# Cross attention on eight cores: first text projection moved ahead of the value product, its squares summed by GpSimd, rounded copies and residual sums made by GpSimd's DMAs

## The chip, the cores and the metric

The kernel runs on all 8 cores of one Trainium2 chip. Each core works on two of the 16 batches, with no exchange between cores. The metric is the device time of the slowest core in microseconds; a kernel's time is the median of its runs.

## What is computed

For each batch, with x of 512 x 512 (text) and ctx of 512 x 384 (audio), all in float32:

```
text_p  = x @ W_text + b_text            Q = layer_norm(text_p) * g1 + beta1
audio_p = ctx @ W_audio + b_audio        K = layer_norm(audio_p) * g2 + beta2,  V = audio_p
scores  = Q @ K^T / sqrt(512)            alpha = softmax(scores)
hidden  = (alpha @ V) @ W_out + b_out
output  = layer_norm(hidden + x) * g_out + beta_out
```

## The kernel before, in words

Every float32 product is made of three products of rounded parts. An operand is split into a high part (`_hi`, type fp32r, the value rounded) and a low part (`_lo`, what is left), and the product is hi x hi + hi x lo + lo x hi. `cut` in the ScalarE block makes a high part by a copy, `rest` in the VectorE or GpSimd block the low part by a subtraction. A tile of 128 partitions by 512 columns in one of eight PSUM banks (S[0..3], R[0..3]) is the unit of work; "text" and "audio" are the two sides, b is the batch, c or k a chunk of 128.

Five engines run hand-written instruction lists, in order, each held back by semaphores only. SyncE (SP) issues the loads and stores. TensorE (PE) does, in this order: ten warm-up products; the audio projections of both batches (`project_audio`, L280, 72 products); the value product W_audio @ W_out (`wv_product`, L346, 36 products into S[0..2]), by which V never has to be projected; the text projection of batch 0 (`project_text0`, L299, 48 products into R[0..3]) and of batch 1 (`project_text1`, L318, L319, L322 for tile 0, L254 for the others, into S[0..3]); within it `sum_text_squares(0)` (L329), one float32 product of a matrix of ones with the added squares of the first text projection, which sums them over the partitions; the scores of batch 0 (L254); the transposes of the exponentials (`transpose_prob`, L369) with `sum_text_squares(1)` ahead of the last four; the product of probabilities and context (`probs_ctx0_lo_last`, L400, L401, L404, then L254); the output products (L420); and the same for batch 1. The last tile is done in two halves (L475).

The layer norms of Q and K need the sum of squares over the hidden axis, which lies on the partitions. ScalarE squares each tile (L522), VectorE adds the four tiles (`add_square`, L783), and then the sum over partitions is made by GpSimd's `partition_all_reduce` for audio (`sum_audio_squares`, L1021) and by TensorE for text. ScalarE turns the sum into an inverse deviation (`inverse_deviation`, L528 and L531), VectorE multiplies it in (`norm`, L789), ScalarE adds beta and rounds (`normed_hi`, L536), VectorE makes the low part (`normed_lo`, L796). The inverse deviations stand in PSUM banks: R[3] for both text batches, S[3] and R[2] for audio.

For each tile of scores VectorE finds the row maximum (`score_max`, L802, L804), and ScalarE makes exponentials (`exps`, L546). The transposed probabilities are cut by ScalarE (`probs_hi`) and VectorE (`probs_lo`, L740).

Off this line: ScalarE cuts batch 1's x columns (`text1_hi`) and the context rows of each batch (`context_hi`); VectorE makes batch 1's x low parts (`rest_text1`, between the value product's low parts and the first text bias); GpSimd makes the low parts of the context rows (`rest_context_rows`, L1026). `res_part` (L894, L898) multiplies W_out by the audio bias, GpSimd sums that over the partitions, adds b_out (L1057) and adds the row to all eight tiles of x (`add_residual`, L1037). Each list is fixed by hand, so an instruction that waits holds back all behind it on its engine.

Of the kernel before, what the change touches and what calls it, by code (L numbers as in the profile page):

```python
# [14 lines left out]
def cross_attention(nc, x_rows, x_cols, ctx_rows, ctx_cols, w_text, w_audio, w_audio_t, w_out, vectors, b_out,  # L15
# [7 lines left out]
    P = 128  # L23
# [22 lines left out]
    with ctx:  # L46
# [12 lines left out]
        res_sum, res_row = sb("res_sum", [P, H]), sb("res_row", [P, H])  # L59
# [38 lines left out]
        wo_hi, wo_lo = pT_hi, pT_lo  # L98
# [32 lines left out]
        s_b_row, s_rows, s_cols = sem("residual_row_landed"), sem("output_rows_landed"), sem("cols_landed")  # L131
# [18 lines left out]
        s_chi, s_clo = sem("c_hi_made"), sem("c_lo_made")  # L150
        s_xres = sem("x_plus_res")
# [46 lines left out]
        def _(sp):  # L198

            for c in range(KD):  # L200
# [18 lines left out]
            sp.dma_start(res_row[:, :], b_out.rearrange("(a h) -> a h", a=1).partition_broadcast(P)).then_inc(s_b_row, DMA)  # L219
# [24 lines left out]
        def _(pe):  # L244
# [40 lines left out]
            def project_text0(k):  # L285

                for n in range(3):
# [7 lines left out]
                    for c in range(KH):  # L295
                        if k == 0 and n == 0:
                            pe.wait_ge(audio.biased, done(1, KH, c))
                        l, r = tile(c, wt_hi, wt_lo, xT_hi, xT_lo)(k)[n]
                        last = nc.tensor.matmul(R[c][:, :], l, r, start=(k == 0 and n == 0),  # L299
# [4 lines left out]
            def project_text1(c, ks=range(KH), lo_last=False):  # L304

                if c < KD and 0 in ks:
                    pe.wait_ge(s_wvlo, c + 1)
                elif 0 in ks:
                    pe.wait_ge(audio.normed, KH)
# [5 lines left out]
                for k in ks:  # L315
                    pe.wait_ge(s_xThi1, k + 1)
# [8 lines left out]
            def sum_text_squares(b):  # L325

                pe.wait_ge(text.biased, done(b, KH, KH - 1))
                pe.wait_ge(text.added, done(b, KH - 1, KH - 2))
                nc.tensor.matmul(text.stats[b][:, :], ones[:, :], text.squares[:, 0, :], start=True,  # L329
                                 stop=True).then_inc(text.summed, 1)  # L330

            def wv_product(k):

                for n in range(3):
# [7 lines left out]
                    for i in range(KD):  # L342
                        if k == 0 and n == 0:
                            pe.wait_ge(audio.biased, i + 1)
                        l, r = tile(i, waT_hi, waT_lo, wo_hi, wo_lo)(k)[n]
                        last = nc.tensor.matmul(S[i][:, :], l, r, start=(k == 0 and n == 0),  # L346
# [4 lines left out]
            def scores(b, t):  # L351
# [8 lines left out]
                if b == 1 and t < KD:  # L360
                    pe.wait_ge(s_pclo, done(0, KD, t))
                elif b == 0 and t == 2:
                    pe.wait_ge(text.normed, KH)
                elif b == 0 and t == 3:
                    pe.wait_ge(audio.normed, 2 * KH)
# [7 lines left out]
            def transpose_probs0(t):  # L373

                pe.wait_ge(s_exp, t + 1)
                for j in range(T):
                    if t == 0:
                        pe.wait_ge(text.biased, done(1, KH, j))
                    transpose_prob(t, j)
# [69 lines left out]
            sum_text_squares(1)  # L449
# [31 lines left out]
        def _(act):  # L481
# [34 lines left out]
            def text1_hi(c):  # L516
                act.wait_ge(s_xT1[c], DMA)
                cut(xT1_hi[:, c, :], xT1_in[:, c, :], s_xThi1)

# [598 lines left out]
```

## Time and profile before

| | us |
|---|---|
| median of 3 runs | 137.95 (137.75 to 138.82) |
| the profiled execution | 138.85 |
| its span on the slowest core (core 4), first to last instruction | 136.6 |
| spans of the eight cores | 134.7 to 136.6 |
| TensorE busy on core 4 | 128.4 (94%) |
| VectorE, ScalarE, GpSimd busy | 94.6, 86.5, 47.7 |

The time of an execution is that of its slowest core and has some 2 us around the span. TensorE's busy time is modelled at its ends; neighbouring products overlap in the listing, so the distance between two starts is what a product costs.

### The profile page before, as it was taken

Reading aid. Unit: us, or ns where it says so; the run is one execution under the profiler, and the core shown is the slowest. Engines: PE = TensorE matmul, PEld = TensorE weight load, DVE = VectorE, ACT = ScalarE, POOL = GpSimd, SP = SyncE. Lnnn points to the kernel's source line nnn. Section 1 sums busy time; section 2 is a strip of 40 time slices with the busy share of each in tenths; the row PEclk is TensorE's granted clock in tenths of the full one; section 3 lists DMA queues with packets and bytes.
Section 4 is the critical chain, followed back from the end, with each engine's and each line's share of the span. In section 5 each row is a group of like instructions: output and inputs, shape, how many; then the busy total and the mean of one; then the engine's idle time right before and its main releaser. Section 6 shows DMA issues by size and latency. Waiting matters only on the chain.

```text
span 136.6 us, 1538 instructions; the slowest of 8 cores (134.7 to 136.6 us)
## 1 busy us (share of the span) xinstructions
PE 128.4 (94%) x509; PEld 106.5 (78%) x509; DVE 94.6 (69%) x152; ACT 86.5 (63%) x179; POOL 47.7 (35%) x42
## 2 busy tenths in 40 slices
PE   7999999999999999999999799999999999999910
PEld 7988888888888887888887478888888988888900
DVE  0538974989999794797999969798322683224780
ACT  3668718999999691796922847691764603813640
POOL 2001000099000004503999980192094000773610
PEclk9998888888888888888888888888888888888885
DMA  4999999999108000000000296000003000021235
GB/s 119 180 293 298 318 349 343 296 260 260 62 7 300 0 0 5 0 0 0 0 0 0 29 106 254 0 0 0 0 6 148 0 0 5 0 84 70 77 131 102
DMA packets 6631, 14.00 MB, mean 103 GB/s; under 512 B 864, under 2 KB 1632, under 8 KB 6368
## 3 DMA queue, kind: packets, MB, share of 16 engines
q1 hardware_dynamic: 6480, 13.78, 34.8%
q10 hardware_dynamic: 144, 0.13, 0.3%
q8 instruction: 4, 0.07, 0.2%
q14 instruction: 3, 0.02, 0.1%
HBM read 11.81 MB, written 2.10 MB: 102 GB/s over the span
## 4 chain that ended last, share of the span: by engine, by line
PE 85%; DVE 9%; ACT 2%; issue 1%; DVEq 0%; POOL 0%; ACTq 0%; POOLq 0%
PE bank L254 30%; PE bank L280 14%; PE bank L420 12%; PE bank L299 9%; PE bank L346 7%; PE bank L428 3%; DVE q_squares L783 2%; DVE xT_lo L796 2%; DVE s_max L802 2%; PE bank L369 2%; PE bank L475 2%; DVE cT_in L789 1%; PE bank L400 1%; PE bank L404 1%; PE bank L319 1%; PE bank L329 1%
## 5 line engine op out<-in xcount | busy, mean ns | idle before, releaser
L1021 POOL PARTITION_ALL_REDUCE k_squares<-k_squares x2 | 6.5, 3244 | 34.6 <-DVE k_squares L783 34.6
L1026 POOL TENSOR_TENSOR c_lo<-c_in,c_hi 128x384 fp32r<-128x384 f32 x8 | 8.7, 1118 | 14.0 <-issue 7.1
L546 ACT ACTIVATE probs<-bank,s_bias 128x512 f32<-128x512 f32 x8 | 5.5, 686 | 11.4 <-DVE s_bias L804 11.3
L1042 POOL TENSOR_TENSOR y<-y,cT_in 128x512 f32<-128x512 f32 x4 | 5.1, 1282 | 18.5 <-ACT y L576 18.5
L740 DVE TENSOR_TENSOR cT_lo<-bank,cT_hi 128x512 fp32r<-128x512 f32 x6 | 4.1, 691 | 9.2 <-ACT cT_hi L483 9.2
L802 DVE TENSOR_REDUCE s_max<-bank 128x1 f32<-128x512 f32 x8 | 5.5, 687 | 5.7 <-PE bank L254 5.7
L420 PE MATMUL bank<-wv_hi,cT_hi 128*128 128x512 f32 x21 | 9.2, 438 | 0.0
L420 PE MATMUL bank<-wv_hi,cT_lo 128*128 128x512 f32 x21 | 9.1, 433 | 0.0
L420 PE MATMUL bank<-wv_lo,cT_hi 128*128 128x512 f32 x21 | 9.1, 433 | 0.0
L254 PE MATMUL bank<-pT_lo,c_hi 128*128 128x512 f32 x20 | 8.7, 433 | 0.0
L254 PE MATMUL bank<-pT_hi,c_hi 128*128 128x512 f32 x20 | 8.7, 433 | 0.0
L254 PE MATMUL bank<-pT_hi,c_lo 128*128 128x512 f32 x20 | 8.7, 433 | 0.0
L536 ACT ACTIVATE qT_hi<-q_raw,cols 128x512 fp32r<-128x512 f32 x8 | 5.6, 723 | 3.0 <-DVE q_raw L789 3.0
L789 DVE SCALAR_TENSOR_TENSOR q_raw<-q_raw,cols,bank 128x512 f32<-128x512 f32 x8 | 5.6, 740 | 2.3 <-ACT bank L531 2.3
L796 DVE SCALAR_TENSOR_TENSOR qT_lo<-q_raw,cols,qT_hi 128x512 fp32r<-128x512 f32 x8 | 7.1, 921 | 0.0
L254 PE MATMUL bank<-xT_lo,qT_hi 128*128 128x512 f32 x16 | 6.9, 433 | 0.0
L254 PE MATMUL bank<-kT_lo,qT_hi 128*128 128x512 f32 x16 | 6.9, 433 | 0.0
L254 PE MATMUL bank<-kT_hi,qT_lo 128*128 128x512 f32 x16 | 6.9, 433 | 0.0
L254 PE MATMUL bank<-kT_hi,qT_hi 128*128 128x512 f32 x16 | 6.9, 433 | 0.0
L254 PE MATMUL bank<-xT_hi,qT_hi 128*128 128x512 f32 x16 | 6.9, 433 | 0.0
L254 PE MATMUL bank<-xT_hi,qT_lo 128*128 128x512 f32 x16 | 6.9, 433 | 0.0
L1037 POOL TENSOR_TENSOR y<-y,res_row 128x512 f32<-128x512 f32 x4 | 6.6, 1676 | 0.1
(167 smaller groups left out, 381.9 us busy)
## 6 DMA issues: line engine op xcount, KB each, us to landing
c_in<-in_ctx_rows SPq DMA_DIRECT2D x2, 768.0 KB, 7.3
y<-in_w_out SPq DMA_DIRECT2D x4, 256.0 KB, 8.2
q_raw<-in_w_text SPq DMA_DIRECT2D x4, 256.0 KB, 9.6
xT_in<-in_x_cols SPq DMA_DIRECT2D x4, 256.0 KB, 9.6
probs<-in_x_cols SPq DMA_DIRECT2D x4, 256.0 KB, 10.7
y<-in_x_rows SPq DMA_DIRECT2D x1, 1024.0 KB, 9.6
xT_in<-in_x_rows SPq DMA_DIRECT2D x1, 1024.0 KB, 5.9
out_rows<-y SPq DMA_DIRECT2D x4, 256.0 KB, 2.5
```

Source lines behind the costliest of these rows:

```text
L254: last = nc.tensor.matmul(psum, l, r, start=(k == 0 and n == 0), stop=(k == chunks - 1 and n == 2))
L280: last = nc.tensor.matmul(audio.banks[b][c][:, :], l, r, start=(k == 0 and n == 0), stop=(k == KD - 1 and n == 2))
L299: last = nc.tensor.matmul(R[c][:, :], l, r, start=(k == 0 and n == 0), stop=(k == KH - 1 and n == 2))
L346: last = nc.tensor.matmul(S[i][:, :], l, r, start=(k == 0 and n == 0), stop=(k == KH - 1 and n == 2))
L420: last = nc.tensor.matmul(R[t][:, :], l, r, start=(k == 0 and n == 0), stop=(k == KD - 1 and n == 2))
L536: nc.scalar.activation(side.hi[b][c], side.raw[b][c], ACT.Identity, bias=cols[:, side.beta, c:c + 1]).then_inc(side.hi_made, 1)
L789: nc.vector.scalar_tensor_tensor(out=side.raw[b][c], in0=side.raw[b][c], scalar=cols[:, side.g, c:c + 1], in1=side.stats[b][:, :], op0=ALU ...
L796: nc.vector.scalar_tensor_tensor(out=side.lo[b][c], in0=side.raw[b][c], scalar=cols[:, side.beta, c:c + 1], in1=f(side.hi[b][c]), op0=ALU. ...
L802: nc.vector.reduce_max(s_max[:, t:t + 1], scores_bank[b][t][:, :], AX.X).then_inc(s_smax, 1)
L1021: nc.gpsimd.partition_all_reduce(audio.squares[:, 1, :], audio.squares[:, 0, :], P, bass.bass_isa.ReduceOp.add).then_inc(audio.summed, 1)
L1026: nc.gpsimd.tensor_tensor(lo, whole, f(hi), ALU.subtract).then_inc(made, 1)
L1037: nc.gpsimd.tensor_tensor(y[:, t, :], y[:, t, :], res_row[:, :], ALU.add).then_inc(s_xres, 1)
```

## The change

It has these parts.

1. TensorE's order: `project_text0` now comes ahead of `wv_product`. It writes S[0..3] (waiting for audio's batch 0 bias), and `wv_product` writes R[0..2] (waiting for audio's batch 1 bias). SP loads W_text and x columns ahead of the value product's factors. The rounded W_out stands in qT_hi and qT_lo, where batch 1's context columns were, so ScalarE waits for the last audio product ahead of it.
2. `sum_text_squares(0)` is gone from TensorE. GpSimd sums the first text batch's squares as it does audio's (`sum_squares`). The second text batch's sum stays on TensorE.
3. Audio's second inverse deviation stands in S[3], first text's in S[3] too, first audio's and second text's in R[3]. So ScalarE waits for the last text bias ahead of it, and the transposes of tile 0 wait, at j = 3, for the audio norms.
4. The high parts of batch 1's x columns and of the context rows are no longer cut by ScalarE: a DMA that GpSimd issues reads them from HBM again and converts to fp32r. VectorE makes batch 0's context low parts (`context_lo0`) in GpSimd's place; GpSimd keeps batch 1's. `rest_text1` now comes ahead of audio's `normed_lo`.
5. GpSimd's nine additions for the residual are replaced by three accumulating DMAs: b_out onto the summed row, and the row onto each batch's x.
6. The lists of ScalarE and VectorE are ordered anew around this. VectorE's and ScalarE's last audio tile of batch 1 moves behind the probabilities.

```diff
-        wo_hi, wo_lo = pT_hi, pT_lo
+        wo_hi, wo_lo = qT_hi, qT_lo
-                    BETA1, (R, S), (R[3], R[3]))
+                    BETA1, (S, S), (S[3], R[3]))
-                     BETA2, (S, R), (S[3], R[2]))
+                     BETA2, (S, R), (R[3], S[3]))
 @block.sync
+            for c in range(KH):
+                sp.dma_start(wt_in[:, c, :], w_text[c * P:(c + 1) * P, :]).then_inc(s_wt[c], DMA)
+                sp.dma_start(xT_in[:, c, :], x_cols[0, :, c * L:(c + 1) * L]).then_inc(s_xT0[c], DMA)
             for k in range(KH):
                 sp.dma_start(waT_in[:, k, :], w_audio_t[k * P:(k + 1) * P, :]).then_inc(s_waT_in[k], DMA)
                 sp.dma_start(wo_in[:, k, :], w_out[k * P:(k + 1) * P, :]).then_inc(s_wo_in[k], DMA)
-            for c in range(KH):
-                sp.dma_start(wt_in[:, c, :], w_text[c * P:(c + 1) * P, :]).then_inc(s_wt[c], DMA)
-                sp.dma_start(xT_in[:, c, :], x_cols[0, :, c * L:(c + 1) * L]).then_inc(s_xT0[c], DMA)
 @block.tensor
-            wv_product(0)
-            wv_product(1)
-            wv_product(2)
-            wv_product(3)
             for k in range(KH):
                 project_text0(k)
+            for k in range(KH):
+                wv_product(k)
             project_text1(0, lo_last=True)
-            project_text1(1)
-            sum_text_squares(0)
-            project_text1(2)
-            project_text1(3)
+            for c in range(1, KH):
+                project_text1(c)
...
-            sum_text_squares(1)
+            sum_text_squares1()
             transpose_probs0(T - 1)
 @block.scalar
             def inverse_deviation(side, b):
-                sums = audio.squares[:, 1, :] if side is audio else text.stats[b][:, :]
+                sums = text.stats[1][:, :] if side is text and b == 1 else side.squares[:, 1, :]
                 act.wait_ge(side.summed, done(b, 1, 0))
+                if side is audio and b == 0:
+                    act.wait_ge(audio.biased, 2 * KH)
+                elif side is audio:
+                    act.wait_ge(text.biased, 2 * KH)
...
             exps(0, 0)
+            inverse_deviation(audio, 1)
             exps(0, 1)
-            normed_hi(audio, 1, 3)
+            normed_hi(audio, 1, 0)
             exps(0, 2)
+            normed_hi(audio, 1, 1)
+            normed_hi(audio, 1, 2)
             exps(0, 3)
             for j in range(T):
                 probs_hi(0, j)
+            normed_hi(audio, 1, 3)
 @block.vector
+            add_squares(text, 0)
             res_part(KH - 1)
+            for c in range(KH):
+                rest_text1(c)
+            for c in range(2):
+                normed_lo(audio, 0, c)
...
+            normed_lo(text, 0, 3)
             add_squares(audio, 1)
+            context_lo0(0)
+            context_lo0(1)
             add_biases(text, 1)
             add_squares(text, 1, (1,))
             score_max(0, 0)
+            context_lo0(2)
+            context_lo0(3)
+            add_squares(text, 1, (2,))
+            score_max(0, 1)
+            for c in range(2):
                 norm(audio, 1, c)
-            score_max(0, 1)
-            add_squares(text, 1, (2, 3))
             score_max(0, 2)
-            for c in range(2):
-                normed_lo(audio, 1, c)
+            for c in (2, 3):
+                norm(audio, 1, c)
+            add_squares(text, 1, (3,))
+            normed_lo(audio, 1, 0)
             score_max(0, 3)
 @block.gpsimd
+            def context_hi(b):
+
+                if b == 0:
+                    pool.wait_ge(s_wvmm, KD)
+                    pool.wait_ge(s_waTlo, KH)
+                else:
+                    pool.wait_ge(s_pcmm, KD)
+                nc.gpsimd.dma_start(c_hi[:, :, :], ctx_rows[b, :, :].rearrange("p (t d) -> p t d", t=T)).then_inc(s_chi[b], DMA)
+            def finish_residual_row():
+
+                pool.wait_ge(s_ressum, 1)
+                nc.gpsimd.dma_start(res_sum[:, :], b_out.rearrange("(a h) -> a h", a=1).partition_broadcast(P),
+                                    accum_op=ALU.add).then_inc(s_res, DMA)
+            def add_residual(b):
+
                 pool.wait_ge(s_x_in[b], DMA)
+                pool.wait_ge(s_res, DMA)
+                nc.gpsimd.dma_start(y_of[b][:, :, :], res_sum[:, :].rearrange("p (a h) -> p a h", a=1).broadcast_to([P, T, H]),
+                                    accum_op=ALU.add).then_inc(s_xres[b], DMA)
-            sum_audio_squares(0)
+            sum_squares(audio, 0)
+            nc.gpsimd.dma_start(xT1_hi[:, :, :], x_cols[1, :, :].rearrange("p (c l) -> p c l", c=KH)).then_inc(s_xThi1, DMA)
+            sum_squares(text, 0)
             pool.wait_ge(s_resparts, KH)
             nc.gpsimd.partition_all_reduce(res_sum[:, :], res_parts[:, :], P, bass.bass_isa.ReduceOp.add).then_inc(s_ressum, 1)
-            sum_audio_squares(1)
-            rest_context_rows(0)
...
+            context_hi(0)
+            finish_residual_row()
+            add_residual(0)
+            add_residual(1)
+            sum_squares(audio, 1)
+            context_hi(1)
+            rest_context_rows1()
```

## Rows read from the trace of the kernel before

**Rows 1.** Busy us of each engine (instructions), PEclk, DMA share, GB/s, by stretch.
```profile
60.20:72.80 12.60, 12.60 (x49) 10.41 (x48) 11.63 (x18) 8.17 (x17) 9.07 (x8) 0.81 0.00 0
72.80:77.20 4.40, 3.59 (x20) 2.35 (x18) 4.37 (x5) 1.56 (x4) 4.40 (x4) 0.81 0.00 0
...
91.80:111.00 19.20, 19.20 (x83) 16.26 (x82) 10.03 (x22) 9.98 (x22) 6.32 (x6) 0.81 0.07 27
```

**Rows 2.** The chain that ended last, in order of time: start us, us, what.
```profile
5.63 19.03 PE bank L280 x72
24.66 9.45 PE bank L346 x36
34.11 12.60 PE bank L299 x48
...
53.02 1.05 PE bank L329 x2
```

**Rows 3.** TensorE's timeline: start us, us, line, op, out<-in, count, idle before.
```profile
72.80 1.75 PE L369 MATMUL bank<-ident,probs 128*128 128x128 f32 x12
74.37 1.23 PE L329 MATMUL bank<-q_squares,ones 128*128 128x512 f32 x2
76.03 0.75 PE L369 MATMUL bank<-ident,probs 128*128 128x128 f32 x4 [0.42 <-ACT probs L546]
77.16 0.52 PE L400 MATMUL bank<-pT_hi,c_hi 128*128 128x512 f32 x1 [0.38 <-ACT pT_hi L483]
...
79.35 1.43 PE L404 MATMUL bank<-pT_lo,c_hi 128*128 128x512 f32 x4
80.61 0.43 PE L254 MATMUL bank<-pT_hi,c_hi 128*128 128x512 f32 x1
```

**Rows 4.** VectorE's timeline, 62 to 80 us.
```profile
62.52 0.69 DVE L783 TENSOR_TENSOR q_squares<-q_squares 128x512 f32<-128x512 f32 x1 [0.42 <-ACT q_squares L522]
...
67.78 3.21 DVE L783 TENSOR_TENSOR q_squares<-q_squares 128x512 f32<-128x512 f32 x2
...
71.69 2.67 DVE L796 SCALAR_TENSOR_TENSOR xT_lo<-cT_in,cols,xT_hi 128x512 fp32r<-128x512 f32 x2
74.29 0.68 DVE L802 TENSOR_REDUCE s_max<-bank 128x1 f32<-128x512 f32 x1
...
75.96 1.75 DVE L796 SCALAR_TENSOR_TENSOR xT_lo<-k_last,cols,xT_hi 128x512 fp32r<-128x512 f32 x1
...
77.72 2.45 DVE L740 TENSOR_TENSOR pT_lo<-bank,pT_hi 128x512 fp32r<-128x512 f32 x4
```

**Rows 5.** GpSimd's timeline.
```profile
27.56 3.26 POOL L1021 PARTITION_ALL_REDUCE k_squares<-k_squares  x1 [15.49 <-DVE k_squares L783]
...
53.22 3.23 POOL L1021 PARTITION_ALL_REDUCE k_squares<-k_squares  x1 [19.11 <-DVE k_squares L783]
63.59 3.92 POOL L1026 TENSOR_TENSOR c_lo<-c_in,c_hi 128x384 fp32r<-128x384 f32 x4 [7.14 <-issue]
```

**Rows 6.** VectorE's timeline, 28 to 47 us.
```profile
30.94 2.73 DVE L740 TENSOR_TENSOR xT_lo<-xT_in,xT_hi 128x512 fp32r<-128x512 f32 x1
...
44.04 2.48 DVE L740 TENSOR_TENSOR pT_lo<-probs,pT_hi 128x512 fp32r<-128x512 f32 x4
```

**Rows 7.** ScalarE's timeline.
```profile
60.14 0.68 ACT L528 ACTIVATE bank<-k_squares,consts 128x512 f32<-128x512 f32 x1
60.86 0.58 ACT L531 ACTIVATE bank<-bank 128x512 f32<-128x512 f32 x1
```

**Rows 8.** DMA issues: KB each and us from issue to landing.
```profile
c_in<-in_ctx_rows SPq DMA_DIRECT2D x2, 768.0 KB, 7.3
...
probs<-in_x_cols SPq DMA_DIRECT2D x4, 256.0 KB, 10.7
y<-in_x_rows SPq DMA_DIRECT2D x1, 1024.0 KB, 9.6
...
res_row<-in_b_out SPq DMA_DIRECT2D x1, 256.0 KB, 6.7
```

More of the change, by code:

```diff
@@ L296, in project_text0 @@
                         if k == 0 and n == 0:
-                            pe.wait_ge(audio.biased, done(1, KH, c))
+                            pe.wait_ge(audio.biased, c + 1)
                         l, r = tile(c, wt_hi, wt_lo, xT_hi, xT_lo)(k)[n]
-                        last = nc.tensor.matmul(R[c][:, :], l, r, start=(k == 0 and n == 0),
+                        last = nc.tensor.matmul(S[c][:, :], l, r, start=(k == 0 and n == 0),
                                                 stop=(k == KH - 1 and n == 2))
@@ L306, in project_text1 @@
                 if c < KD and 0 in ks:
-                    pe.wait_ge(s_wvlo, c + 1)
+                    pe.wait_ge(text.biased, c + 1)
                 elif 0 in ks:
-                    pe.wait_ge(audio.normed, KH)
+                    pe.wait_ge(text.normed, KH)
                 of = tile(c, wt_hi, wt_lo, xT1_hi, xT1_lo)
@@ L323, in project_text1, with sum_text_squares1 @@
                 last.then_inc(text.product_made, 1)
[L325 to L329, printed above, removed]
+            def sum_text_squares1():
+                pe.wait_ge(text.biased, done(1, KH, KH - 1))
+                pe.wait_ge(text.added, done(1, KH - 1, KH - 2))
+                nc.tensor.matmul(text.stats[1][:, :], ones[:, :], text.squares[:, 0, :], start=True,
                                  stop=True).then_inc(text.summed, 1)
@@ L343, in wv_product @@
                         if k == 0 and n == 0:
-                            pe.wait_ge(audio.biased, i + 1)
+                            pe.wait_ge(audio.biased, done(1, KH, i))
                         l, r = tile(i, waT_hi, waT_lo, wo_hi, wo_lo)(k)[n]
-                        last = nc.tensor.matmul(S[i][:, :], l, r, start=(k == 0 and n == 0),
+                        last = nc.tensor.matmul(R[i][:, :], l, r, start=(k == 0 and n == 0),
                                                 stop=(k == KH - 1 and n == 2))
@@ L378, in transpose_probs0 @@
                         pe.wait_ge(text.biased, done(1, KH, j))
+                    if t == 0 and j == 3:
+                        pe.wait_ge(audio.normed, 2 * KH)
                     transpose_prob(t, j)
@@ L537, in normed_hi @@
                                      bias=cols[:, side.beta, c:c + 1]).then_inc(side.hi_made, 1)
-            def context_hi(b):
-                act.wait_ge(s_c_in[b], DMA)
-                for t in range(T):
-                    cut(c_hi[:, t, :], c_in[:, t, :], s_chi)
             def exps(b, t):
@@ L559, in add_bias @@
                 act.wait_ge(side.product_made, done(b, KH, c))
+                if b and c == 0:
+                    act.wait_ge(side.biased, KH)
                 if b and side is text:
@@ L579, in residual_sum1 @@
             def residual_sum1(t):
-                act.wait_ge(s_xres, done(1, T, t))
+                act.wait_ge(s_xres[1], DMA)
                 nc.scalar.activation(y_squares[:, t, :], y_of[1][:, t, :], ACT.Copy,
@@ L639, in _ @@
                 first_audio_hi(c)
-            for k in range(KH - 1):
-                wv_factor_hi(k)
+            first_text_hi(0)
+            first_text_hi(1)
             act.wait_ge(s_cols, DMA)
@@ L673, in _ @@
                 square(text, 0, c)
-            context_hi(0)
+            for c in range(2):
+                normed_hi(audio, 0, c)
+            for c in range(KH):
+                square(audio, 1, c)
             inverse_deviation(text, 0)
+            wv_minus_means()
             normed_hi(text, 0, 0)
             normed_hi(text, 0, 1)
+            wv_centred_hi(0)
             normed_hi(text, 0, 2)
+            wv_centred_hi(1)
+            normed_hi(audio, 0, 2)
+            normed_hi(audio, 0, 3)
+            wv_centred_hi(2)
             add_bias(text, 1, 0)
@@ L701, in _ @@
             probs_ctx_hi(0, 2)
-            context_hi(1)
             for t in range(T):
@@ L956, in _ @@
                 probs_lo(0, j)
+            normed_lo(audio, 1, 3)
             probs_ctx_lo(0, 0)
@@ L1017, in add_square, with sum_squares @@
                                         ALU.add).then_inc(side.added, 1)
-            def sum_audio_squares(b):
-                pool.wait_ge(audio.added, done(b, KH - 1, KH - 2))
-                nc.gpsimd.partition_all_reduce(audio.squares[:, 1, :], audio.squares[:, 0, :], P,
-                                               bass.bass_isa.ReduceOp.add).then_inc(audio.summed, 1)
+            def sum_squares(side, b):
+                pool.wait_ge(side.added, done(b, KH - 1, KH - 2))
+                nc.gpsimd.partition_all_reduce(side.squares[:, 1, :], side.squares[:, 0, :], P,
+                                               bass.bass_isa.ReduceOp.add).then_inc(side.summed, 1)
             def rest(lo, whole, hi, hi_made, hi_at, made):
```

133 lines of the change are left out of this document (53 added, 80 removed).

## The prediction

> **What bounds the kernel now.** I read the page's busy shares first (TensorE 94%), then the stretches, then the chain, then TensorE's own timeline. The stretches show TensorE busy for 12.60 of 12.60 us and for 19.20 of 19.20, at a granted clock of 0.81, which is 0.81 of the upper level of 2.4 GHz; the one stretch inside the kernel where it is not full is 72.80 to 77.20, with 3.59 of 4.40 us [rows 1]. The chain says the same: audio, value and text products follow each other end to end [rows 2]. 72 products in 19.03 us and 48 in 12.60 make 0.263 us for one of 512 columns. So the time is TensorE's work plus the holes in its line, and a part of the change counts only if it takes a product away, closes a hole, or makes a new one.
>
> The holes stand in TensorE's timeline [rows 3]. The float32 sum of the second text squares starts at 74.37 and costs 1.05 (its twin in rows 2: 1.05), so TensorE is free at 75.42; the last four transposes start at 76.03: a hole of 0.61. The first product with the context starts at 77.16, 1.13 after them, where four transposes cost 0.52 (12 took 74.37 - 72.80 = 1.57, 0.13 each): 0.6 of latency, since ScalarE must first cut a tile. Third, the four products of L404 take 80.61 - 79.35 = 1.26 where 4 x 0.263 = 1.05: 0.21 of waiting for low parts.
>
> Why the 0.61? VectorE takes the last score maximum at 74.29 [rows 4], while the scores ended at 72.80 and by estimate a maximum can follow 0.2 behind: 1.3 late, of which 0.7 was covered by the transposes and the sum. It was late for this reason: the two low parts ahead of it took 2.67, 1.34 each, and the two additions before that 3.21, 1.6 each, against 0.60 to 0.66 for the same work elsewhere (0.69 listed for one addition in rows 4, 2.48 for four subtractions in rows 6). All of these ran beside GpSimd's elementwise work that began at 63.59 [rows 5]. The low part at 75.96 took 1.75 and held up the probabilities' low parts, which began at 77.72 and made the 0.21.
>
> The Trainium skill, in "SBUF — State Buffer" (Who interferes with whom), says that a VectorE instruction with two SBUF inputs and a GpSimd instruction that reads SBUF block each other. By that rule the trace agrees (1.3 to 1.75 against 0.66), and it would take the slow rows away together with GpSimd's additions.
>
> **Part by part.** (a) The product that goes. `sum_text_squares(0)` is 1.05 us on the chain [rows 2], in a stretch with no hole. Nothing takes its place on TensorE: -1.05.
>
> (b) The new order. The sum of products is the same. I lay it out with the durations of rows 2: text 0 from 24.66 to 37.26, value product to 46.71, text 1 to 59.3, scores from 59.2 to 71.75 (72.80 less 1.05). What must be ready: text's first parts by 24.66. Their loads are now issued where the value factors' were, and landed by some 10.7 us after issue at the worst [rows 8], about 18; ScalarE cuts two chunks before audio's bias and two after; a chunk is three of its steps, of 0.6 to 0.7 by the size of those in [rows 7], so 2 us at most, and lasts TensorE 12.60 / 4 = 3.15. The value factors are cut by about 34, needed from 37.26. Cover 3 us or more: cost nothing; were it gone, each us would cost one.
>
> (c) x's high parts by a GpSimd DMA. It is issued behind the first all-reduce (3.26 us [rows 5], ending near 31.5). No row shows a DMA of GpSimd, nor one that converts. Nearest rows: 5.9 to 10.7 us from issue to landing on SP's queue, 9.6 for 1,024 KB [rows 8]; so 38 to 43. VectorE wants it at about 43, TensorE at 46.71. From below the edit is worth nothing to the chain (ScalarE is spared four steps, but it is not on the chain); from above it costs what the landing is past 47. I take nothing, nearest to the 9.6.
>
> (d) The sum of text squares on GpSimd takes 3.23 where TensorE took 1.05. The first text product ends at 37.3 and not 46.7, so its squares are added at about 42.5, summed at 45.8, and ScalarE's two steps (0.68 and 0.58 [rows 7]) give 47. VectorE then has, from 43: four subtractions (2.5), four norms, eight low parts, three value low parts at 0.66 (9.9) and some 2 us of waits on ScalarE: 57.5. TensorE needs the last low part with the fourth chunk of the first scores, at 59.2 + 3 x 0.79 = 61.5. Cover 4 us. Should an all-reduce lengthen one VectorE subtraction by 2.1 us, as at 30.94 (2.73 against 0.62 [rows 6]), it is still covered. Nothing.
>
> (e) From the scores on. Between 63.5 and 72 VectorE has two context subtractions (0.46 each by 384 columns against 512), two additions, four norms, one low part and two maxima with their bias (0.75): 0.9 + 1.2 + 2.6 + 0.7 + 1.5 = 6.9 us of work in 8.4. GpSimd now does nothing elementwise there, since the context low parts went to VectorE (1.9 us) and the additions to DMAs. I expect the last maximum at about 72.2, 0.3 late, against 0.7 of cover. The hole of 0.61 goes: -0.61. The low parts of the probabilities then start right behind ScalarE's first cut: -0.21. The hole ahead of the first context product stays. Were contention as before, both would stay: bounds 0 and -0.82; I take -0.82, because the rows name the cause and the cause is removed.
>
> (f) The residual row and additions by DMA have no row either. Nearest are 6.7 for b_out's row and 5.9 to 9.6 for 1,024 KB [rows 8]; the first reader of x plus residual is the output step, behind 36 context products that begin at about 75.3 and last 9.5, and issue is near 57: over 25 us of cover. Batch 1's context DMA is issued behind those products, near 85; GpSimd then has a pause like the 7.14 at 63.59 and four subtractions (3.92 [rows 5]): done near 98. It is needed after batch 1's scores, which begin near 90 and last 12.6. Nothing.
>
> (g) What is queued behind GpSimd's new waits. It stands still for b_out's DMA before it may issue the residual DMAs, and audio's second sum is behind them. All-reduces end at 49.1, context and b_out DMAs follow, landing at 6.7 to 7.3: about 57; two issues; free at 58 to 59. Audio's squares are added by VectorE only at 59.5, so the sum is made by 62.8 (3.23). ScalarE wants it behind the first exponential, at 64. Cover to about 65.
>
> **Sum.** -1.05 - 0.61 - 0.21 = -1.87 us of the profiled 138.85: 136.98, or 0.9865. From the median of 137.95 that is 136.1. The profiled execution is 0.9 above the median, but the terms are of one core and the same in both. Cores differ in the middle term (the slowest span is 136.6, others are up to 1.9 less), so 0.3 either way.
>
> **Rivals.** R1, VectorE too full: it takes over the context's low parts and its list before the first maximum is tight (audio's squares, two context subtractions, two biases, one addition: 59.2 to 62.8, where the maximum is free at 62.4). With a 2 us delay by an all-reduce here [rows 6] the last maximum stays late, and only the product goes: 137.95 - 1.05 = 136.9. For it: 11.63 of 12.60 us busy before [rows 1]. Against it: 3.3 us of that were contention (3.21 + 2.67 less four times 0.64).
>
> R2, the other side, slower: GpSimd's converting and adding DMAs are slow. Place: GpSimd waits for b_out's row, and audio's second sum, hence ScalarE's exponentials 1 to 3 and four norms, stand behind. The sum is late for use once the row lands after 61; each us more costs one, gain and loss cancel at 63, and 1% slower is at 64.5. At 15 us in place of 8 for the pair (64.5) the time is 139.4. For it: no row shows such a DMA, and the same rate would hold x's high parts too (they decide at 15 us, by 47). Against: HBM and queue are idle there (DMA share 0.00 in rows 1). The rule of "SBUF — State Buffer" on GpSimd's descriptors, which VectorE's two-port instructions can starve, points to this rival, and by it the time would be that of R2; whether it acts here no row shows.
>
> R3, GpSimd changes code between an all-reduce and a DMA, as it did for 7.14 us between an all-reduce and a subtraction ([rows 5]; nothing else was missing). Three such changes ahead of audio's second sum put it from 62.8 to at least 70, 5 past the 65: 136.1 + 5 = 141. Against: a DMA issue need not be the same code as a subtraction, and no row tells. "GPSIMD Engine Reference" (Instruction dispatch) speaks of some 6 us when newly loaded code is first called; the 7.14 of the row is what I use.
>
> R4, it does what it says, but something small in the new order opens holes of 0.2 to 1 us at 24.7, 37.3 or 46.7: 136.4 to 137.2.
>
> **Numbers.** Forecast (135.7 to 136.5): 0.48. R1 0.16, R4 0.14, R2 0.15, R3 0.07. About 1% is what a measurement of this kernel can tell from no change, that is 136.57 and 139.33. Faster: the forecast and a third of R4, 0.53. Within 1%: R1, the rest of R4 and a fifth of R2, 0.28. Slower 0.19. The range runs from 135.6 to 139.4: below it hardly anything is left out, above it most of R2 and R3, some 0.18.
>
> **What would show it.** Right: no float32 sum in the text 1 products; text 0 starting at 24.7 and each block end to end; the distance from the sum's start to the last four transposes 1.05 and not 1.66; L404's four in 1.05; VectorE's two-input steps at 0.66 between 63 and 76; first context product near 75.3. Wrong: a hole at 46.7 that a DMA ends; VectorE waiting for x's or the context's high parts; ScalarE waiting for GpSimd's audio sum between the first and second exponential; pauses of 7 us on GpSimd before the DMAs; the last maximum over 0.7 late.

## The result, and the profile after

The changed kernel takes 141.71 us (median of 4 runs, 140.82 to 142.11) where the kernel before took 138.07 beside it (4 runs). The ratio is 1.0215, with a 95% interval of 1.0172 to 1.0258: 2% slower, where 1.3% faster was forecast, and above the range of 135.6 to 139.4 us. The profiled execution took 140.82, with a slowest span of 138.3 (core 4). On that core TensorE's last product starts at 132.34 and stood at 129.87 before: 2.47 late. This is the part of the loss that one trace explains; the last store landed some 0.8 us faster than in the trace of before, so that the span grew by 1.7 only.

The page's fourth part, the chain that ended last, by engine, says it first. VectorE now has a third of it; the first line is of the kernel before, the second of the changed kernel.

```profile
PE 85%; DVE 9%; ACT 2%; issue 1%; DVEq 0%; POOL 0%; ACTq 0%; POOLq 0%
PE 55%; DVE 35%; ACT 4%; issue 3%; DVEq 1%; POOL 0%; ACTq 0%; POOLq 0%
```

In the chain of before TensorE's blocks followed each other [rows 2]. Now its timeline has a hole in the second text projection (start, us, line, op, out<-in, count, idle before):

```profile
48.37 0.69 PE L321 MATMUL bank<-pT_lo,wt_hi 128*128 128x512 f32 x2
50.87 1.40 PE L321 MATMUL bank<-pT_lo,wt_hi 128*128 128x512 f32 x2 [1.81 <-DVE pT_lo L732]
52.07 0.63 PE L253 MATMUL bank<-pT_hi,wt_hi 128*128 128x512 f32 x1
52.49 0.63 PE L253 MATMUL bank<-pT_lo,wt_hi 128*128 128x512 f32 x1
...
54.52 0.43 PE L253 MATMUL bank<-pT_hi,wt_hi 128*128 128x512 f32 x1
...
74.99 0.56 PE L370 MATMUL bank<-ident,probs 128*128 128x128 f32 x3
75.92 1.38 PE L370 MATMUL bank<-ident,probs 128*128 128x128 f32 x9 [0.36 <-DVE k_last L786]
77.12 1.23 PE L328 MATMUL bank<-q_squares,ones 128*128 128x512 f32 x2
78.70 0.75 PE L370 MATMUL bank<-ident,probs 128*128 128x128 f32 x4 [0.34 <-ACT probs L540]
79.83 0.52 PE L403 MATMUL bank<-pT_hi,c_hi 128*128 128x512 f32 x1 [0.38 <-ACT pT_hi L482]
...
82.02 1.22 PE L407 MATMUL bank<-pT_lo,c_hi 128*128 128x512 f32 x4
83.07 0.43 PE L253 MATMUL bank<-pT_hi,c_hi 128*128 128x512 f32 x1
```

Four products (L321) take from 48.37 to 52.07, 3.70 where 4 x 0.263 = 1.05: +2.65. The six behind them take 2.45 and not 1.58: +0.87. The twelve transposes take 2.13 against 1.57 in [rows 3]: +0.56, at the new wait at j = 3 for an audio norm (part 3 of the change). The distance from the sum's start to the last four is 1.58 against 1.66: -0.08. The sum that is gone gives -1.05. The first product behind the audio projections starts 0.28 earlier; in the timelines of before and of the changed kernel it is

```profile
24.49 0.96 PE L346 MATMUL bank<-pT_hi,c_hi 128*128 128x512 f32 x3
24.21 1.22 PE L298 MATMUL bank<-xT_hi,wt_hi 128*128 128x512 f32 x4
```

(the 24.66 of [rows 2] is the start of a piece of the chain, 0.17 later). Together that is 2.67, and the first context product stands at 79.83 against 77.16, 2.67 late. The four products of L407 behind it take 1.05 and not 1.26, as forecast, which leaves 2.46 for the last product.

The stretches around the hole (busy us and instructions by engine, PEclk, DMA share, GB/s):

```profile
44.00:47.00 3.00, 3.00 (x13) 2.51 (x12) 3.00 (x3) 0.72 (x2) 2.64 (x1) 0.81 0.17 38
...
49.00:51.00 2.00, 0.19 (x2) 0.13 (x1) 2.00 (x2) 2.00 (x7) 2.00 (x1) 0.80 1.21 315
51.00:54.00 3.00, 3.00 (x7) 2.19 (x8) 3.00 (x6) 0.67 (x3) 1.64 (x3) 0.50 0.92 273
54.00:57.00 3.00, 3.00 (x12) 2.46 (x12) 2.29 (x5) 3.00 (x6) 0.00 (x0) 0.78 0.91 259
```

TensorE was busy for 0.19 of 2.00 us, and then its granted clock was 0.50, the lower level of 1.2 GHz, until about 54: the +0.87.

That happened on this core alone. The other seven have the same hole (1.81 to 1.97 us), and their granted clock stayed at 0.81; core 0, for one:

```profile
51.00:54.00 3.00, 2.95 (x11) 2.21 (x12) 3.00 (x6) 0.67 (x2) 1.59 (x3) 0.81 1.01 223
```

Counted from the first product behind the audio projections, their scores begin at 37.09 to 37.26 us, where core 4's begin at 38.18. Yet the last product starts at 108.12 to 108.29 on all eight (core 4: 108.13): on the seven, TensorE waits 1.45 for the audio norm where core 4 waits 0.36. So the end is not set by TensorE's clock or its early hole.

What did TensorE wait for? VectorE's timeline:

```profile
44.17 0.74 DVE L895 SCALAR_TENSOR_TENSOR res_parts<-y,cols,res_parts 128x512 f32<-128x512 f32 x1
44.84 6.58 DVE L732 TENSOR_TENSOR pT_lo<-probs,pT_hi 128x512 fp32r<-128x512 f32 x4
51.34 1.40 DVE L793 SCALAR_TENSOR_TENSOR kT_lo<-k_raw,cols,kT_hi 128x512 fp32r<-128x512 f32 x2
...
64.24 3.07 DVE L732 TENSOR_TENSOR c_lo<-c_in,c_hi 128x384 fp32r<-128x384 f32 x2
...
69.94 1.03 DVE L732 TENSOR_TENSOR c_lo<-c_in,c_hi 128x384 fp32r<-128x384 f32 x2
...
76.96 0.68 DVE L799 TENSOR_REDUCE s_max<-bank 128x1 f32<-128x512 f32 x1
```

The four low parts of x (`rest_text1`) took 6.58 and not the 2.48 of [rows 6]: 4.1 more, twice 2.05. The tile's own view shows that two of the four were held, as the shortest took 0.68, the longest 2.73, and the median stands halfway between:

```profile
L732 DVE TENSOR_TENSOR pT_lo<-probs,pT_hi x4: 678/1702/2730, 44.8 to 50.7; 128x512 fp32r<-128x512 f32 x4
```

The first two context low parts took 3.07, the other two 1.03: 2.04 more. GpSimd's timeline shows what stood beside them:

```profile
28.70 3.62 POOL L1028 PARTITION_ALL_REDUCE k_squares<-k_squares  x1 [18.26 <-DVE k_squares L780]
...
44.36 3.66 POOL L1028 PARTITION_ALL_REDUCE q_squares<-q_squares  x1 [11.31 <-DVE q_squares L780]
47.92 3.34 POOL L1077 PARTITION_ALL_REDUCE res_sum<-res_parts  x1
...
60.59 1.32 POOL L1059 DMA_DIRECT2D y<-res_sum  x1 [7.95 <-DMA res_sum<-in_b_out]
...
64.42 3.47 POOL L1028 PARTITION_ALL_REDUCE k_squares<-k_squares  x1 [1.21 <-DVE k_squares L780]
...
99.31 3.91 POOL L1033 TENSOR_TENSOR c_lo<-c_in,c_hi 128x384 fp32r<-128x384 f32 x4 [8.87 <-issue]
```

Beside each sum over the partitions one VectorE operation with two SBUF inputs became 2.05 longer, the next to start behind the sum's start: with 44.36 and 47.92 two of the x low parts, with 64.42 one of the first two context low parts. The sum at 28.70 goes with 29.12, where a low part of W_text took 2.73, as the x low part of [rows 6] did beside the sum at 30.72 of the kernel before. VectorE works almost without a pause from 25.7 to 77.7, so nothing takes such a delay up, and the last maximum, taken at 74.29 in [rows 4], is taken at 76.96: 2.67 late, exactly what the first context product is late by.

**Theory 1**: VectorE's list is the bound up to the last maximum; the change puts three sums beside two-input SBUF work on it, 2.05 us each, two of them directly ahead of TensorE's deadline. **Theory 2**, the rival: the hole at 48.4 and the low clock behind it are the loss, 3.5 us, because x's low parts come too late in the list; bring them forward and it is gone.

### The profile page after: what moved, and what is told of

Same layout as the page of the kernel before. It is cut to its first block, busy times and chain, and to the rows that moved or that the text cites. A ratio compares the mean times of both kernels' runs of the same rounds, so it can differ in the third digit from the quotient of the medians.

```text
span 138.3 us, 1532 instructions; the slowest of 8 cores (137.7 to 138.3 us)
## 1 busy us (share of the span) xinstructions
PE 128.8 (93%) x507; PEld 106.6 (77%) x507; DVE 97.1 (70%) x156; ACT 80.7 (58%) x167; POOL 38.7 (28%) x36
## 4 chain that ended last, share of the span: by engine, by line
PE 55%; DVE 35%; ACT 4%; issue 3%; DVEq 1%; POOL 0%; ACTq 0%; POOLq 0%
PE bank L253 20%; PE bank L279 13%; PE bank L423 12%; DVE pT_lo L732 5%; DVE c_lo L732 4%; PE bank L431 3%; DVE q_squares L780 3%; DVE k_squares L780 2%; DVE q_raw L764 2%; DVE kT_lo L793 2%; DVE wt_lo L737 2%; DVE qT_lo L793 2%; DVE k_raw L786 2%; PE bank L370 2%; DVE s_max L799 2%
## 5 line engine op out<-in xcount | busy, mean ns | idle before, releaser
L1028 POOL PARTITION_ALL_REDUCE k_squares<-k_squares x2 | 7.1, 3543 | 19.5 <-DVE k_squares L780 19.5
L517 ACT ACTIVATE q_squares<-q_raw 128x512 f32<-128x512 f32 x8 | 4.8, 632 | 8.5 <-DVE q_raw L764 8.4
L1042 POOL DMA_DIRECT2D c_hi<-in_ctx_rows x2 | 1.2, 582 | 22.0 <-PE bank L253 22.0
L1028 POOL PARTITION_ALL_REDUCE q_squares<-q_squares x1 | 3.7, 3657 | 11.3 <-DVE q_squares L780 11.3
L732 DVE TENSOR_TENSOR pT_lo<-probs,pT_hi 128x512 fp32r<-128x512 f32 x4 | 6.6, 1703 | 0.0
```

Of the source, the lines that this page charges most:

```text
L517: nc.scalar.activation(side.squares[:, c, :], side.raw[b][c], ACT.Square).then_inc(side.squared, 1)
L732: nc.vector.tensor_tensor(lo, whole, f(hi), ALU.subtract).then_inc(made, 1)
L1028: nc.gpsimd.partition_all_reduce(side.squares[:, 1, :], side.squares[:, 0, :], P, bass.bass_isa.ReduceOp.add).then_inc(side.summed, 1)
```

## The experiments

All ratios are to the kernel before, run on the same chip.

The last column is the distance from TensorE's first product behind the audio projections to its last product, on the eight cores of the one profiled execution of each kernel.

| kernel | ratio (95% interval) | distance, us |
|---|---|---|
| before | 1 | 105.08 to 105.67 |
| changed | 1.0215 (1.0172 to 1.0258) | 108.12 to 108.29 |
| e1, changed, x low parts first | 1.024 (1.0192 to 1.0289) | 108.02 to 108.47, one core 109.03 |
| e2, changed, one sum less | 1.0082 (1.0055 to 1.0109) | 106.07 to 106.20, one core 108.10 |
| e3, before + residual by DMA | 0.9946 (0.9923 to 0.9969) | 104.52 to 104.54 |
| e4, before + text sum on GpSimd | 0.9967 (0.9927 to 1.0007) | 104.48 to 104.66, two cores 105.44 and 106.69 |
| e5, changed, new order around the three sums | 0.9906 (0.9868 to 0.9944) | 103.74 to 103.77 |
| e6, before + both of e3 and e4 | 0.9886 (0.9852 to 0.992) | 103.83 to 103.85 |
| e7, changed, context low parts later | 1.013 (1.007 to 1.0189) | 106.22 to 106.24 on three cores, 107.22 to 109.00 on five |
| e8, changed, text sum back on TensorE | 1.0072 (1.0037 to 1.0107) | 106.07 to 106.20, two cores 106.55 and 106.65 |
| e9, e5 without its audio and context part | 1.0052 (1.0017 to 1.0087) | 105.63 to 105.70 |

**e1: the x low parts ahead in VectorE's list.**

```diff
             add_biases(text, 0)
+            for c in range(KH):
+                rest_text1(c)
...
             res_part(KH - 1)
-            for c in range(KH):
-                rest_text1(c)
```

> The changed kernel with batch 1's x low parts made ahead of the first text squares' additions, so that no sum over partitions stands beside them. Theory 1 (VectorE's list is what ends last from 44 to 78 us, because each sum over partitions on GpSimd holds up one VectorE instruction with two SBUF inputs for about 2.05 us; TensorE's hole at 48.4 is hidden beneath it): the hole and the clock's fall behind it are gone, but the sums now hold up another two-input step, so only about 1 to 1.5 us of the 3 come back, and the last score maximum stays the late one (0.990 to 1.0 of the changed kernel; about 1.012 of the kernel before). Theory 2 (the loss is TensorE's hole of 2.65 us at 48.4 and the lower clock behind it, 0.87 us): all 3.5 us come back, below the kernel before (0.997 of it or less).

1.024, no gain at all. VectorE's timeline of e1:

```profile
40.77 2.49 DVE L732 TENSOR_TENSOR pT_lo<-probs,pT_hi 128x512 fp32r<-128x512 f32 x4
...
47.35 3.39 DVE L793 SCALAR_TENSOR_TENSOR kT_lo<-k_raw,cols,kT_hi 128x512 fp32r<-128x512 f32 x2
...
64.27 4.06 DVE L732 TENSOR_TENSOR c_lo<-c_in,c_hi 128x384 fp32r<-128x384 f32 x2
...
77.97 0.68 DVE L799 TENSOR_REDUCE s_max<-bank 128x1 f32<-128x512 f32 x1
```

The x low parts take 2.49, and the hole at 48 is gone. But the squares are added later, so the text sum is later, and what is in its way now is held (3.39 for two low parts against 1.40); TensorE runs end to end to 55.6 and then waits 1.58 for a norm of the queries, with a granted clock of 0.50 from 58 to 61. The last maximum is taken at 77.97, a microsecond later still; most of that microsecond is of this core alone, where the sum follows directly behind the issue of the residual DMA and the context low parts are held by 3.03 and not 2.04. On the other seven cores the distance is about that of the changed kernel, though on two of them no clock fell. Theory 2 falls: closing the hole gives nothing back. Theory 1 had promised about 1 us here and was wrong on that size. One hold-up is gone from VectorE's list, as the residual row's sum finds VectorE waiting; but the text sum is 2.5 us later, and VectorE now waits 1.16 and 1.49 us for ScalarE's steps behind it, so that it reaches audio's squares at 62.07, as in the changed kernel (62.04).

**e2: one sum less.** The partition sum of the residual row is left out, and the unsummed parts are added instead; all else is there.

```diff
-            nc.gpsimd.partition_all_reduce(res_sum[:, :], res_parts[:, :], P, bass.bass_isa.ReduceOp.add).then_inc(s_ressum, 1)
```

> The changed kernel without the sum over partitions of the residual row on GpSimd (that sum is left out, the rows of the partitions are used unsummed). Theory 1: the four x low parts take 4.5 us in place of 6.58 (one of them held up, not two), all of VectorE's line behind them is 2.05 earlier, and the time falls by about 2 us (1.007 of the kernel before). Theory 2: the hole at 48.4 shrinks to 0.3 us and the clock doesn't fall, so the time falls by about 3.2 us (0.998).

1.0082, so one sum that no product waits for costs 0.0133 of 138.5, 1.8 us; the distance is about 2.0 shorter on seven cores. The x low parts, from VectorE's timeline:

```profile
45.21 4.53 DVE L732 TENSOR_TENSOR pT_lo<-probs,pT_hi 128x512 fp32r<-128x512 f32 x4
...
75.29 0.68 DVE L799 TENSOR_REDUCE s_max<-bank 128x1 f32<-128x512 f32 x1
```

4.53 against 6.58: one hold-up of 2.05 less. TensorE's four products now take 1.44, so the hole is all but closed, and still the kernel is slower than before: the rival's 0.998 is outside the interval.

**e3 and e4: two parts of the change alone, in the kernel before.** e3 takes the residual DMAs (GpSimd's `finish_residual_row` and `add_residual` as in the diff above, placed ahead of audio's second sum); e4 takes the text sum.

```diff
-            sum_text_squares(0)
...
+            sum_squares(text, 0)
             sum_squares(audio, 1)
```

> The kernel before with one part of the change: b_out and the residual row are added by accumulating DMAs from GpSimd's queue in place of nine elementwise additions on GpSimd. The prediction's step on the slow VectorE rows: without GpSimd's additions beside them the two square additions and three low parts go from 1.3 to 1.75 us each to 0.6 to 0.66, the last four transposes start 1.05 and not 1.66 behind the sum's start, L404's four take 1.05: 0.82 us less, 0.994 of the kernel before. Rival: the context low parts still run on GpSimd at 63.6 to 67.5 and hold VectorE up: 0.997 to 1.0.

> The kernel before with the first text squares summed over partitions by GpSimd and no other part of the change. TensorE does 1.05 us less. The prediction's step (TensorE's work is what counts): 1.05 us less, 0.992. Theory 1 (a sum on GpSimd holds up one two-input VectorE instruction by 2.05 us, wherever VectorE is the late one): the added sum falls beside audio's square additions near 51, which are held up by 2.05 us in a stretch where VectorE then waits 2.28 us anyway, so it costs little there; but audio's second sum starts 3 us later and with it GpSimd's additions, which now hold up VectorE later: 0.990 to 1.0.

e3 gives 0.9946, 0.75 us. VectorE's timeline of e3:

```profile
67.85 1.49 DVE L782 TENSOR_TENSOR q_squares<-q_squares 128x512 f32<-128x512 f32 x2
...
70.72 1.40 DVE L795 SCALAR_TENSOR_TENSOR xT_lo<-cT_in,cols,xT_hi 128x512 fp32r<-128x512 f32 x2
73.08 0.69 DVE L801 TENSOR_REDUCE s_max<-bank 128x1 f32<-128x512 f32 x1 [0.95 <-PE bank L253]
```

1.49 where [rows 4] have 3.21, 1.40 where they have 2.67, and VectorE now waits 0.95 for the scores: the last maximum follows TensorE, and the sum and the last four transposes are 1.06 apart (74.44 and 75.50), with no hole.

e4 gives 0.9967, and its interval just includes 1, though a product of 1.05 us is gone. TensorE's timeline of e4:

```profile
73.45 1.23 PE L329 MATMUL bank<-q_squares,ones 128*128 128x512 f32 x2
76.00 0.75 PE L369 MATMUL bank<-ident,probs 128*128 128x128 f32 x4 [1.33 <-ACT probs L545]
...
78.73 0.63 PE L401 MATMUL bank<-pT_hi,c_lo 128*128 128x512 f32 x1
```

The sum starts 0.92 earlier, the last four transposes at 76.00 as before (76.03), because VectorE takes its last maximum at 74.27 as before: here the gain became a hole. And products behind that hole are 0.43 apart for a while, at the lower clock level. This is the slowest core, and the time is its time; one other is like it (the two-addition group took 3.27 and 3.10 us on these two). On the other six cores that group took 2.1 to 2.3, the last maximum is earlier, and the distance is 0.4 to 1.2 us shorter than the distances before. So the time of the product counts as far as VectorE's maximum is early too, and in this kernel that differs from core to core.

**e6: both together.** The edits of e3 and e4.

> The kernel before with two parts of the change and its old order: the residual by accumulating DMAs, and the first text squares summed by GpSimd. Theory 1: the first gave VectorE 1.3 us of room at the last score maximum, the second takes 1.05 us of TensorE's work away but not of VectorE's; together 1.05 + 0.6 to 0.8 us less, 0.987 of the kernel before, unless audio's square additions held up at 51 (2.05 us, 1 us of it covered) come through: 0.990.

0.9886, 1.6 us faster than before and the lowest ratio of all versions here, though e5's interval overlaps its own. TensorE's timeline of e6:

```profile
73.97 1.23 PE L328 MATMUL bank<-q_squares,ones 128*128 128x512 f32 x2
75.02 0.70 PE L368 MATMUL bank<-ident,probs 128*128 128x128 f32 x4
```

1.05 apart, as the prediction wanted. The two gains are 0.0054 and 0.0033 alone and 0.0114 together. The sum at 51.32 holds up the three additions in this kernel too (4.13 for 2.28), where VectorE has 1.03 us to wait behind them anyway. The distance is 1.54 shorter than on core 4 before, not 1.87: the product and both losses of (e) are gone, but ScalarE waits until 54.96 for GpSimd's sum, which TensorE had done by 53.9, and the stretch from the first score to the first transpose takes 12.97 and not 12.60.

**e5: the changed kernel, in an order where nothing with two SBUF inputs stands at the start of a sum.**

```diff
 VectorE
             for k in range(KH - 1):
                 res_part(k)
             add_biases(text, 0)
+            for c in range(KH):
+                rest_text1(c)
+            res_part(KH - 1)
+            add_squares(text, 0)
+            for c in range(KH):
+                norm(audio, 0, c)
...
-            context_lo0(0)
-            context_lo0(1)
             add_biases(text, 1)
             score_max(0, 0)
             add_squares(text, 1, (1,))
+            for t in range(T):
+                context_lo0(t)
 GpSimd
             finish_residual_row()
+            sum_squares(audio, 1)
             add_residual(0)
             add_residual(1)
```

ScalarE squares audio's second batch ahead of the first two `normed_hi`. No work is added or left out.

> The changed kernel with only the order of instructions altered, so that no two-input VectorE instruction stands at the start of a sum over partitions: x's low parts ahead of text's square additions, all four audio norms (one input in PSUM) beside the text sum, text norms ahead of audio's low parts, the context low parts behind the first score maximum, and audio's second sum ahead of the residual DMAs. Theory 1 (VectorE's list ends last because three sums hold up two-input instructions by 2.05 us each): all three delays go, TensorE is the bound again and the hole at 48 goes too; 4.5 to 5 us less than the changed kernel, 0.986 to 0.990 of the kernel before, which is what the prediction had forecast. Rival (VectorE's list is too long even undisturbed, by the 1.9 us of context low parts): 1.0 or more of the kernel before.

0.9906, just outside what Theory 1 expected (0.986 to 0.990, most of which lies within the interval), and far from the rival's 1.0 or more: 0.031 or 4.3 us better than the changed kernel by order alone, where 4.5 to 5 were expected. VectorE's and then GpSimd's timeline of e5:

```profile
39.33 2.48 DVE L732 TENSOR_TENSOR pT_lo<-probs,pT_hi 128x512 fp32r<-128x512 f32 x4
...
44.59 2.72 DVE L786 SCALAR_TENSOR_TENSOR k_raw<-k_raw,cols,bank 128x512 f32<-128x512 f32 x4
...
64.62 1.95 DVE L732 TENSOR_TENSOR c_lo<-c_in,c_hi 128x384 fp32r<-128x384 f32 x4
...
72.56 0.68 DVE L799 TENSOR_REDUCE s_max<-bank 128x1 f32<-128x512 f32 x1
```

```profile
44.77 3.23 POOL L1024 PARTITION_ALL_REDUCE q_squares<-q_squares  x1 [11.74 <-DVE q_squares L780]
47.91 3.31 POOL L1073 PARTITION_ALL_REDUCE res_sum<-res_parts  x1
...
61.92 3.23 POOL L1024 PARTITION_ALL_REDUCE k_squares<-k_squares  x1 [9.32 <-DVE k_squares L780]
```

The sums are as long as ever; the four norms beside the one at 44.77 read one input from PSUM and take 2.72 (0.66 each), undisturbed. The last maximum is at 72.56, 4.4 earlier than in the changed kernel.

**e7, e8, e9: parts of it.** e7 is the changed kernel with only the context low parts moved as in e5; e9 is e5 without that and without the move in GpSimd's list; e8 is the changed kernel with the text sum on TensorE again, behind the value product.

```diff
                 wv_product(k)
+            sum_text_squares0()
             project_text1(0, lo_last=True)
...
-            sum_squares(text, 0)
```

> The changed kernel with batch 0's context low parts moved behind the first score maximum, so that audio's second sum finds VectorE at instructions that read PSUM. Theory 1: the 3.07 us of two context low parts become 1.0, the last maximum is 1.9 us earlier, but TensorE, held back by its own hole at 48.4 and the lower clock, isn't free for the last four transposes before 77.6 (now 78.7): 1.1 us less, 1.013 of the kernel before. Rival (VectorE's delay there is the length of its list, not the sum): no change, 1.02.

> The changed kernel with the first text squares summed by TensorE again, right behind the value product; 1.05 us more of TensorE's work. Theory 1: x's low parts are held up once and not twice (4.5 us, not 6.58), the hole at 48.4 all but goes, VectorE is 2.05 us earlier throughout, and 2 us come back although TensorE has more to do: 1.007 of the kernel before. Theory of the prediction (TensorE's work counts): 1.05 us more, 1.029.

> The changed kernel with the new order around text's and the residual's sums only; audio's second sum stays where the change put it, with two context low parts beside it. Theory 1 (each sum costs VectorE 2.05 us where a two-input instruction stands at its start, and the costs add up along one list): the hole at 48 is gone, x's four low parts take 2.5 us, the two context low parts still take 3.07; the last maximum is 1.5 to 2 us later than with all three sums freed, so 0.9906 + 0.013 = 1.003 of the kernel before (1.000 to 1.006). Theory 2 (the early hole of TensorE is the loss): as with all three freed, 0.990.

1.013, 1.0072 and 1.0052, by the first theory's numbers each time (e9 near the upper end of its bounds; e7's interval is wide and just leaves out the rival's 1.02). e8 is the plainest: it adds 1.05 us of work to TensorE and is 2.0 us faster (1.0215 - 1.0072), because the x low parts then take 4.53 and not 6.58. From e9 to e5, which frees the third sum's victim and puts that sum ahead of the residual DMAs, it is 0.0146, 2.0 us again; one hold-up on VectorE's list costs about 2 us of time there. By the distances it is about 2.0 in e2 and e8 and 1.9 from e9 to e5. In e7 it is 1.9 on the three cores whose clock stayed at 0.81; on the other five the clock fell behind the hole at 48, and with VectorE's list shorter that is no longer hidden.

## Why the prediction was wrong, point by point

- **(a), -1.05.** The product is gone, but the forecast had it on the path without asking whether the last maximum can come earlier too. e4 shows that alone it brings 0.3% and perhaps nothing: on the slowest core the maximum is as late as before. Together with (e), in the old order (e6), 1.6 of the 1.87 us came, and 1.54 by the distance.
- **(b), (c), (f), (g).** They cost nothing, as forecast. Text 0, value product and text 1 start at 24.21, 36.82 and 46.27, end to end. (g) had audio's second sum made by 62.8; it is made at 67.9, as VectorE's list reached the squares late, and ScalarE, later still, takes it at 70.72 without a wait. The DMAs that no row showed were cheap (us to landing, in the page's DMA rows of the changed kernel):

```profile
c_hi<-in_ctx_rows POOLq DMA_DIRECT2D x2, 768.0 KB, 6.6
...
pT_hi<-in_x_cols POOLq DMA_DIRECT2D x1, 1024.0 KB, 6.4
...
y<-res_sum POOLq DMA_DIRECT2D x1, 1024.0 KB, 8.2
xT_in<-res_sum POOLq DMA_DIRECT2D x1, 1024.0 KB, 12.8
...
res_sum<-in_b_out POOLq DMA_DIRECT2D x1, 256.0 KB, 8.3
```

- So **R2** fell: b_out's wait is 7.95 long and ends at 60.59, and audio's sum waits for VectorE's squares, not for the queue. **R3** fell too: no pause stands ahead of a DMA issue; the only one is the 8.87 ahead of batch 1's context low parts, with cover. **R4** isn't what happened: the starts at 24.2, 36.8 and 46.3 have no hole.
- **(d) is the step that failed.** It said: "Should an all-reduce lengthen one VectorE subtraction by 2.1 us, as at 30.94, it is still covered. Nothing." The size of the hold-up was right (2.05). The count was wrong: the residual row's sum is queued directly behind the text sum, and both fall on the four x low parts. And the cover was measured at the wrong deadline. The 4 us are to the scores' need of the last low part; in between stands TensorE's need of the x low parts, at 48.4, eight products behind the block's start at 46.3, and with 2.5 us of work from 44.84 (the forecast had 43) that cover was 1 us. Two hold-ups, 4.1 us, were put into it.
- **(e), VectorE's list.** The additions' contention is indeed gone and the -0.21 came (L407 to its follower: 1.05); of the -0.61 only 0.08 did (1.58 and not 1.05 from the sum to the last four), as the last maximum, forecast for 72.2, came at 76.96. But the list up to the last maximum had been summed without the hold-up by audio's own sum at 64.42, on context low parts that the change brings to VectorE, and from a start that (d) had made too early. e3 shows that the term itself was sized right where the list has slack (0.82 forecast, 0.75 measured).
- **R1** named the right place and one such delay, but stopped at "only the product goes", 136.9. There are three delays of 2.05, 6.1 us in all, and the last maximum stands 4.4 us later than in e5, which has none of them. The list itself is not too long: e5 does all of its work. The slower side had been given to R2, where it was not.

"SBUF — State Buffer" of the Trainium skill (Who interferes with whom) says that a VectorE instruction with two SBUF inputs contends with a GpSimd instruction that reads SBUF, for a port pair that only one of them can hold. The prediction used this for the additions; for the sums it took the 2.1 us of one row. The runs agree in kind: operations with two SBUF inputs are held, those with one in PSUM are not (e5's norms). In size the measurement differs: sums of 3.2 to 3.7 us hold VectorE by 2.05, not by their full length.

What stays open: 2.47 us are explained on core 4, and the ratio stands for 3.0. The spans of the slowest cores average 139.1 us in the changed kernel and 136.2 before, 2.9 more. The time outside the span also varies with the kernel, 2.2 to 2.3 us before, 2.4 to 2.6 in the changed kernel, 1.8 to 2.1 in e2, e4, e6 and e8; no run tells why. So 0.3 to 0.4 us of what the ratios of these four give against the kernel before is not inside the span, and for e4 that is the whole gain: the slowest cores' spans that stand behind its ratio average 136.3. Nor does a run tell why a hold-up is 2.05 us long.

## What to carry to other kernels

Before giving GpSimd a sum over partitions, write down what VectorE runs at its start, and count one hold-up for each sum; where VectorE's list is continuous and is the bound, each cost about 2 us here, and reordering so that PSUM-reading work stands there took no work away and gave all of it back (e5). Work moved ahead of a sum makes the sum later, and what waits for it too: in e1 those waits cost what one hold-up less had gained. Take cover from the next deadline of each thing in the list, not from the last one. And a product taken from TensorE is worth its length only if the next outside result it waits for comes earlier as well. Read more than the slowest core: here the hole and the low clock of one core looked like the loss, and the seven others showed that they were not.

## What the runs showed of the hardware

- A partition sum of 128 x 512 float32 on GpSimd takes 3.2 to 3.7 us and adds 2.05 us to the VectorE operation with two SBUF inputs that starts some 0.2 to 0.5 us behind its start (1.85 in e6, 1.99 in e1). Where it followed directly behind the issue of a residual DMA it took 4.05 and 4.24 us and added 2.62 and 3.03 (e8, e1). A second operation beside the same sum isn't held: beside the sum at 28.70, 3.62 long, the one at 29.12 took 2.73, and the next, 128 x 384 at 31.78, took 0.55.
- After TensorE had stood for 1.81 us its granted clock was 0.50 for some 3 us (51 to 54) on core 4 of the changed kernel; on the seven others, with holes of 1.81 to 1.97, it stayed at 0.81. In e1, with holes of 1.56 to 1.58, it fell on some cores and not on others, and in e4 on the core with a hole of 1.33 but not on the one with 1.17. No run tells what decides it.
- Converting DMAs issued by GpSimd land in 6.4 us for 1,024 KB and accumulating ones in 8.2 and 12.8, where plain loads of 1,024 KB took 5.9 to 9.6 ([rows 8] and the page of before), and issuing them costs GpSimd 0.56 to 1.8 us each.
